# Three scores of the next batch ahead of its branch, and the root's seed 15 units later

## What was changed

The scores of units 0, 1 and 2 of the next batch are issued in front of the branch, one ahead of each of the last three lifts of this batch, with a semaphore of their own (`early`). The first half of the value block of tile 34, which stood behind the branch, is issued ahead of the third of them; the wait for the next batch's stacks moves there too. For the first batch the three scores stand right ahead of its branch. The three seed operations on DVE follow the masks of units 62, 63 and 64, and no longer those of 47, 48 and 49.

```diff
+EARLY = 3
...
-ROOT_AT = 47
+ROOT_AT = 62
...
+            def early_score(v, b, par):
+
+                pe.wait_ge(expd, at(b, VB, v + 1))
+                scores(v, par, True).then_inc(early, 1)
+
...
-                            score(v, b, par, large)
+                            if large or v >= EARLY:
+                                score(v, b, par, large)
...
-                        elif not first:
+                        elif not first and n + i > 0:
                             values(GB + g, b - 1, 1 - par, i)
-                for k in range(LB - LIFT_LAG, LB):
-                    lift(k, b, par, large)
+                if not last:
+                    pe.wait_ge(stacks_in, at(b, 16 * STACK_DMAS, 32 * STACK_DMAS))
+                for k in range(LIFT_LAG):
+                    if not last:
+                        if k == 2:
+                            values(GB - VALUES_LAG, b, par, 0)
+                        early_score(k, b + 1, 1 - par)
+                    lift(LB - LIFT_LAG + k, b, par, large)
...
             def batch(b, par, first=False, last=False):
-                pe.wait_ge(stacks_in, at(b, 16 * STACK_DMAS, 16 * STACK_DMAS))
+                if first:
+                    pe.wait_ge(stacks_in, 16 * STACK_DMAS)
+                    for k in range(EARLY):
+                        early_score(k, 0, 0)
...
-                dve.wait_ge(scored, at(b, VB, v + 1))
+                if v < EARLY and not large:
+                    dve.wait_ge(early, at(b, EARLY, v + 1))
+                else:
+                    dve.wait_ge(scored, at(b, VB, v + 1))
```

More of the change, by code:

```diff
@@ L177, in gat_layer @@
         scored = sem("scored")
+        early = sem("early")
         masked = sem("masked")
@@ L283, in large_scores @@
                 sp.wait_ge(stacks_in, at(b, 16 * STACK_DMAS, 16 * STACK_DMAS))
+                sp.wait_ge(early, at(b, EARLY, EARLY))
                 if b == 0:
@@ L628, in groups @@
                     pe.sem_inc(big_turned, 1)
+                    pe.sem_inc(scored, EARLY)
                 for n in range(GB):
@@ L856, in large_scores, with relu_mask @@
                 nc.vector.tensor_copy(max_rows[:, :], z[0:MAXIMA, 0, 0:P]).then_inc(big_parts, 1)
-            def relu_mask(v, b, par):
+            def relu_mask(v, b, par, large):
                 st, c = v // SV, v // UNITS % NT
@@ L918, in units @@
                 for v in range(VB):
-                    relu_mask(v, b, par)
+                    relu_mask(v, b, par, large)
                     if v - PREP_LAG in PREP_AT[VALS_ROUNDS:] and not last:
```

## The program it belongs to

```python
feats   = jnp.einsum('bnf,hfo->bhno', h, kernel)
f_self  = jnp.einsum('bnf,hfd->hbnd', h, attention_kernel)
f_other = jnp.einsum('bnf,hfd->hbdn', h, attention_kernel_2)
scores  = jnp.einsum('hbnd,hbdm->hbnm', f_self, f_other)
masked  = a_h * scores
masked  = jnp.where(masked >= 0, masked, 0.2 * masked) / jnp.sqrt(jnp.float32(ATT))
masked  = masked + jnp.where(a_h == 0, -1e9, 0.0)
attn    = jax.nn.softmax(masked, axis=-1) * jnp.where(a_h == 0, 0.0, 1.0)
node    = jax.nn.relu(jnp.einsum('bhnm,bhmo->bhno', attn, feats) + bias)
x = _layernorm(x + node)      # over 64 features; B, N, F = 8, 1500, 64; H, OUT, ATT = 4, 16, 16
```

## The kernel as it stood

| | |
|---|---|
| time, median of 3 runs | 839.91 us (839.79 to 840.04) |
| the profiled execution | 838.31 us, its span 836.6 us |
| PE busy | 769.3 us (92%) |
| DVE busy | 736.5 us (88%) |
| ACT busy | 670.4 us (80%) |
| POOL busy | 312.6 us (37%) |
| granted TensorE clock, mean | 0.973 |
| mask on DVE, L864 | 1152 of them, 696.0 us, 676 ns each |
| idle time of DVE before L864 | 63.0 us, of it 62.0 until a matmul of L560 |
| chain that ended last | PE 69%, DVE 22%, ACT 2% |
| in that chain | DVE vs L889 1%, DVE nwt L891 1% |

### Its profile

How to read it: one execution, slowest core, us unless ns; L and a number is a source line. 1 busy time by engine, 2 the same in 40 slices (tenths; PEclk the granted TensorE clock), 3 DMA queues, 4 the chain that set the end, 5 groups by cost and what they waited for, 6 DMA issues and landing times.

```text
span 836.6 us, 18749 instructions
## 1 busy us (share of the span) xinstructions
PE 769.3 (92%) x7260; PEld 251.7 (30%) x7260; DVE 736.5 (88%) x1337; ACT 670.4 (80%) x1293; POOL 312.6 (37%) x423
## 2 busy tenths in 40 slices
PE   4299999999999999999999999999999999999991
PEld 3133233322323332332333223332233333233330
DVE  2298998899988999899988999889998899899991
ACT  1289898888978887888878888788897888798881
POOL 3024513433515246154332454253361534522133
PEclk9699999999999999999999999999999999999996
DMA  9896597258982588756983569815888458853100
GB/s 248 200 286 119 201 238 192 72 98 237 231 213 62 148 179 233 186 114 199 176 198 122 114 216 260 206 50 95 236 225 213 96 149 160 230 155 58 16 20 21
DMA packets 195726, 135.39 MB, mean 162 GB/s; under 512 B 177488, under 2 KB 177488, under 8 KB 195632
## 3 DMA queue, kind: packets, MB, share of 16 engines
q1 hardware_dynamic: 192800, 131.65, 63.7%
q10 hardware_dynamic: 2832, 2.49, 1.6%
HBM read 87.79 MB, written 9.36 MB: 116 GB/s over the span
## 4 chain that ended last, share of the span: by engine, by line
PE 69%; DVE 22%; ACT 2%; DMA 2%; issue 2%; ACTq 1%; POOL 1%; POOLq 0%; DVEq 0%
PE z L560 33%; PE numer L592 29%; DVE z L864 18%; PE misc L495 3%; ACT probs L775 2%; PE misc L535 2%; PE misc L501 1%; DMA w_val<-in_L_gnn_kernel 1%; PE misc L488 1%; DVE vs L889 1%; ACTq L228 1%; DVE nwt L891 1%; DMA other_st<-parts_dram 1%; PE z L495 1%; DVE norm L807 0%
## 5 line engine op out<-in xcount | busy, mean ns | idle before, releaser
L864 DVE SCALAR_TENSOR_TENSOR z<-z,maskT 128x512 f32<-128x512 f32 (+1 forms) x1152 | 696.0, 676 | 63.0 <-PE z L560 62.0
L775 ACT ACTIVATE probs<-z 128x512 f32<-128x512 f32 (+1 forms) x1152 | 623.2, 591 | 130.6 <-PE z L560 112.7
L560 PE MATMUL z<-self_st,other_st 64*128 64x512 f16 (+1 forms) x2304 | 413.1, 381 | 36.1 <-DVE z L864 15.0
L592 PE MATMUL numer<-probs,vals 128*32 128x256 f32 (+1 forms) x4608 | 359.6, 388 | 0.6
L560 PEld LDWEIGHTS z<-self_st,other_st 64*128 64x128 f16 x2304 | 113.6, 93 | 357.4 <-ACT probs L775 207.3
L369 POOL TENSOR_SCALAR mask<-edges 128x1500 int16<-128x1500 f32 x96 | 138.6, 1444 | 42.4 <-DMA edges<-in_adj 35.3
L592 PEld LDWEIGHTS numer<-probs,vals 128*32 128x32 f32 x4608 | 93.9, 108 | 159.1 <-ACT probs L775 83.7
L403 POOL TENSOR_TENSOR sums<-sums,rden 128x256 f32<-128x256 f32 x24 | 14.9, 622 | 308.9 <-DVE rden L875 308.9
L422 POOL TENSOR_SCALAR mean<-mean 128x4 f32<-128x4 f32 x24 | 5.5, 228 | 126.7 <-DVE mean L878 126.7
L394 POOL TENSOR_TENSOR part<-proj,part 128x512 f16<-128x512 f32 x21 | 23.8, 1158 | 0.0
L495 PE MATMUL misc<-xT,w_proj 128*128 128x512 f32 (+1 forms) x56 | 23.7, 525 | 0.0
(11 more groups left out here) (64 smaller groups left out, 218.8 us busy)
## 6 DMA issues: line engine op xcount, KB each, us to landing
edges<-in_adj SPq DMA_DIRECT2D x88, 750.0 KB, 6.0
parts_dram<-part SPq DMA_DIRECT2D x14, 384.0 KB, 4.6
self_st<-parts_dram SPq DMA_DIRECT2D x56, 96.0 KB, 3.3
other_st<-parts_dram SPq DMA_DIRECT2D x56, 96.0 KB, 4.0
edges<-in_adj SPq DMA_DIRECT2D x8, 468.8 KB
x_sb<-in_x SPq DMA_DIRECT2D x8, 352.0 KB
out<-cent SPq DMA_DIRECT2D x8, 352.0 KB
maskT<-mask SPq DMA_TRANSPOSE x96, 4.2
```

What stands on the lines that cost most here:

```text
L560: return nc.tensor.matmul(z[:, v % BUFS, 0:WIDTH[st]], other_st[par][rows, h // RG, c * P:(c + 1) * P], self_st[par][rows, h // RG, st * W ...
L592: m = nc.tensor.matmul(numer[h * OW:(h + 1) * OW, cols], vals[par][:, c, h, :], probs[:, g % PROBS, h, cols], start=c == 0 and half == 0, ...
L775: nc.scalar.activation(slot, bank, ACT.Exp, scale=LOW).then_inc(expd, 1)
L864: nc.vector.scalar_tensor_tensor(bank, bank, FLOOR, maskT[(par + st) % 2][:, c, 0:WIDTH[st]], ALU.max, ALU.mult).then_inc(masked, 1)
```

## Timing with the edit

The edit saved 3.2% of the run time.

The changed kernel takes 812.39 us (median of 4 runs, 811.55 to 813.85) against 839.85 us (4 runs, 839.37 to 840.04): ratio 0.9676, 95% interval 0.9659 to 0.9692, so 27.5 us less.

The account below looks back on a forecast made before the run. DVE was taken to set the pace between batches and to lie in the chain at the seed. From 839.9 us, 5 us for boundaries and 10 us for the seed gave 825 us, stated as 826 us, range 820 to 833.

Parts of the forecast that it names:

- boundary term: Seven batch boundaries, where DVE idles 1.73 us for the first score: scores issued earlier give about -5 us in all.
- seed term: Two slow DVE seed operations, moved into GpSimd's gap, take about 0.16 us each: about -10 us over seven batches.
- the price of a boundary: At each batch boundary DVE still waits for its own branch, 0.8 to 1.1 us, so 0.6 to 0.9 us is gained.
- TensorE becoming the limit: In the prep rounds TensorE is busy throughout; of 1.8 us at the seed, only 1.4 to 1.5 us goes through.
- The value block ahead of the last lift: Before the batch's branch: it fills a wait but may push the last lift back by about 0.4 us.

## Afterwards

### Why the prediction was right in direction and half the size

Forecast: 826 us out of 839.9 (820 to 833), from a boundary term of 5 us and a seed term of 10 us. Measured: 812.39 us against 839.85 us, outside the range. Two steps failed: the price of a boundary, and TensorE's clock, which the sum put at nothing.

**The seed of the root: right in mechanism, and in size partly by luck.** It was said that two DVE operations on 12 numbers a partition take 1.13 and 1.02 us only because GpSimd makes masks at that time, that they take about 0.16 us fifteen units later, and that this gives about 10 us. They take 0.16 and 0.17 us there, each of the six batches that had masks at that time is 1.8 us shorter, 10.9 us in all; the seventh had no mask running and gave nothing. The forecast counted seven batches at 1.4 to 1.5 us, as it took off some for TensorE becoming the limit; nothing was lost to that, and the two errors nearly cancel. With this move alone the kernel took 825.93 us, which holds some of the clock's gain too. With the operations put at unit 88 instead, under four other masks, they took 0.46, 1.02 and 1.02 us and ended about 0.03 us after a mask's end each time, and the kernel took 828.0 us. That is waiting, not slower work. The Trainium skill, "SBUF — State Buffer", section "SBUF: two separate sides", says that DVE and GpSimd share a pair of SBUF ports under an exclusive lock, which on DVE's side concerns operations in a mode that uses both of its ports or with two SBUF inputs, and that the one that comes later "fully blocks". By that rule such a DVE operation would end just behind the GpSimd operation that holds the pair, and the traces agree: so did the three at unit 88, before the change the two that ended at 169.60 and 171.13 us beside masks of GpSimd that ended at about 169.57 and 171.10 us, and with them all 54 slow seed operations of four traces, each 0.025 to 0.029 us behind a mask. No trace shows in which mode they ran. Not every DVE operation was held: its sums of 128x256 numbers in SBUF kept their 0.41 us under the same masks.

**The three scores ahead of the branch: right in kind, too small.** The step that failed was that DVE, once its scores are ready, would wait for its own branch, taken to cost what TensorE's shows, 0.8 to 1.1 us. DVE's branch shows as nothing: the last three masks of a batch and the first four of the next take 4.17 us in one piece. DVE's idle time at the first boundary fell from 1.73 to 0.60 us and each of the three boundaries without any change of clock got 1.2 us shorter, where 0.6 to 0.9 us were forecast: 8.4 us if all seven gave that. DVE's first three masks behind the boundary need nothing that TensorE still has to do, and they cover TensorE's pause.

**The value block ahead of the last lift: wrongly feared.** It was said that it fills a wait but may push the last lift back by 0.4 us. It does so by 0.3 us (the lift starts 0.37 us after the last mask's end, with the block left behind the branch 0.06 us), and that costs next to nothing: TensorE resumes 1.22 to 1.26 us after the last mask's end in the changed kernel, 1.22 to 1.27 us with the block left behind the branch, and 1.18 to 1.24 us in the kernel before. With the block left behind the branch the kernel took 815.89 us, 3.5 us more; about half of the 1.2 us at each boundary is this block's.

**TensorE's clock: not in the sum at all.** This is the largest step that was left out. The forecast was read from the first boundary, one of the three that kept the clock. Before, TensorE was idle for about 0.8 us at each boundary; behind four of the seven the granted clock then stood at 0.5 (1.2 GHz) for 3.4 us, and those boundaries gained 2.5 us and not 1.2 us: 1.3 us more each, 5.3 us. That it is the clock was shown by filling the pause of the old kernel with four useless transposes: the scores came no earlier and DVE idled 1.71 us as before, yet those four boundaries got 0.9 to 1.3 us shorter, 4.7 us in all, and the other three didn't move. With the transposes and the seed's move together no half clock was left, and the kernel took 822.75 us. The Trainium skill, "TensorE: Matmul & The Clock Gate", "Part 1: The HAM clock gate", describes a gate between these two rates that follows how busy TensorE has been. The granted clock in this trace agrees: it is 1.00 or 0.50. How long the idle time at the branch was doesn't decide alone: with the three scores ahead and the value block behind the branch TensorE was idle there for as long as before (0.79 to 0.85 us), and the clock stayed at 1.00 behind all seven boundaries. It had more to do just ahead of that pause, 1.15 to 1.21 us out of 2 us in place of 0.81 to 0.88 us. So the three scores, which close small gaps ahead of the pause, were enough for that once the seed had moved, and the pause itself need not be shorter.

**The two halves meet in the clock.** The forecast added them as if they were separate. The slow seed starves TensorE as the boundary does (busy 1.26 of 2 us), and can be followed by half clock as well: with the scores ahead alone the kernel took 825.11 us, with two half-clock stretches behind the slow seed at 1.2 us each. With the seed's move alone it took 825.93 us, with two such stretches behind boundaries. Stretches between the ramp at the start and the end were missing only in the traces of the three kernels in which both places were mended. In the total this hardly shows: the halves alone gave 13.9 and 14.7 us, which add up to 28.6 us, and the whole gave 27.5 us (by the traces 12.5 and 12.9, against 26.3 us).

**The start: not in the sum.** The first mask of the kernel starts at 37.54 us and not at 38.90 us; the first three scores no longer stand behind a branch. In the four kernels without the scores ahead it started at 38.3 to 39.6 us, in the four with them at 37.1 to 38.2 us, 1.3 us earlier on average. Kernels with the same start differ among themselves by up to 1.3 us, so the average of four is what this rests on. That the branch is the reason is argued from this and was not tried by itself.

**The main cause.** Of 26.3 us of span, 10.9 us are DVE no longer waiting for GpSimd's masks at the seed; 8.4 us are scores and values issued ahead of TensorE's pause of 1.25 us at each boundary; 5.3 us are TensorE's clock, which no longer falls behind the boundaries; 1.7 us are the start. The line between scores and clock is good to 0.6 us: with the pause only filled, the clock alone gave 4.7 us, which leaves 9.0 us to the scores and values. The timed medians differ by 1.2 us more than the two profiled executions' spans do. Before's profiled execution (838.31 us) lay 1.5 us below its median; whether its other runs had one half-clock stretch more stays open.

### What to carry to other kernels

Here an operation on a dozen numbers that took over 1 us was waiting for another engine. Where you see one, set its end beside the ends of the other engines' instructions, and move it into their gap. Work that doesn't depend on a branch belongs ahead of the last wait before it, scores for the next engine and filler alike, since the pause behind that wait came anyway in all eight kernels. Before pricing a gap of TensorE by its idle time, read the granted clock of the few microseconds behind it, at every repetition and not only at the first: here an idle time of 0.8 us was followed by a further loss of 1.3 us in four of seven places. A place mended alone can leave the loss to the next one.

### What the runs showed of the hardware

- A DVE tensor_scalar of 128x12, f32 or int32, takes 0.16 us alone; issued while GpSimd ran a tensor_scalar of 128x1500 (1.44 us), it ended 0.025 to 0.029 us after that operation's end in all 54 cases of four traces, and took up to 1.20 us. Under the same GpSimd operations DVE's masks, with an operand in PSUM, kept their 0.6 us, its sums of 128x256 in SBUF their 0.41 us, and its operations on a single partition their 0.20 us.
- Where a batch ends, TensorE waits for DVE's last mask, loads a flag and branches on it; the first matmul behind the branch started 1.18 to 1.27 us after that mask's end at 52 of the 56 boundaries of eight kernels, and 1.31 to 1.38 us at the other four. How much of this is the load and how much the branch was not measured. The same code on DVE showed no gap where its masks had been ready ahead of the branch.
- TensorE's granted clock fell from 2.4 to 1.2 GHz for 3.4 us (once for 6.8 us) behind batch boundaries at which it had just been idle for 0.75 to 0.81 us, and behind the slow seed, where it had been busy for 1.26 of 2 us, in some batches and not in others of the same kernel. With the same idle time at the branch, but more matmuls ahead of it, it did not fall at any of seven boundaries. A stretch of 3.4 us cost 0.9 to 1.35 us of the kernel's time.
